# Turning the softmax probabilities by transposing DMAs in an attention and feed-forward layer on eight cores

## The chip, the cores and the metric

One Trainium2 chip, 8 cores. Each core works on half of the query rows of one of four sequences (two cores share a sequence, taking alternate blocks of 128 rows) and writes only its own rows. The metric is the device time in microseconds of the slowest core.

## The reference

`x` is 4 sequences of 8192 rows of 1024 numbers, and the attention is causal over the whole sequence:

```
q, k, v = x@Wq, x@Wk, x@Wv
attn    = softmax(causal(q@k.T) / 32)
x       = layernorm(x + (attn@v)@Wo)
H       = gelu((x@U1)@V1 + b1)          # 1024 -> 256 -> 4096
x       = layernorm(x + (H@U2)@V2 + b2) # 4096 -> 256 -> 1024
```

## The kernel before, in words

**Algebra.** The weights are multiplied first: M = Wq·Wkᵀ/32 and W = Wv·Wo. For a group of 512 own query rows the kernel computes Z = M·x (L572), scores = Z·xᵀ (L588), the row maxima on VectorE (DVE, L917), the exponentials on ScalarE (ACT, L792, written to `p_sb` with the query rows on the partitions), the sum of the key rows weighted by them (L620) and its product with W (L693, "wo"). Then come the residual and the first normalisation on DVE (L1047, L947, L955), the product with U1 (L724), V1 (L738) with gelu on ACT (L894), U2 (L746), V2 (L772) and the second normalisation.

**Groups and chunks.** There are NG = 8 groups. Group g sees 2g+2 chunks of 512 keys, the last two of them (2g and 2g+1) on the diagonal, where a tile j of 128 query rows takes only 128(j+1) keys. So score and sum cost the same matmuls: 32 of 512 columns for a full chunk, and 20 such for a diagonal one.

**Turning.** The weighted sum needs the probabilities with the keys on the partitions. In the kernel before, TensorE (PE) turns them: `turn_tile` (L598 to L605) transposes up to four 128x128 blocks of one (chunk, j) into a PSUM bank, ACT (odd j, L859) or DVE (even j, L935) copies the bank back to `p_sb`, after DVE has rescaled the block to the common row maximum (L928, which needs `fac`, L798, made after the last score tile of the row). The sum goes over output tiles e = 0..7 in two accumulator banks: e = 0 and 1 chunk by chunk while the chunks are turned, then e = 2..7 one after another, each over all chunks. The normalised rows are turned in the same way (L712, copied by ACT, L879) between the tiles of Z of the next group.

**Order of a group on PE before:** scores of chunks 1 to last; 8 turned tiles; for each chunk its e = 0, 1 and the turning of the chunk two ahead; e = 2..7; wo; Z tiles 0 to 5 of group g+1; the turned rows; Z tile 6; U1; Z tile 7; V1 and U2 interleaved (a U2 step follows V1 by three tiles); the first score chunk of group g+1; V2.

**Queues.** The order is written by hand for each engine, with counting semaphores. SP issues the loads in the order of their use: key chunks (L416) and value tiles (L422) share the five 1 MB slots of `x_ring`, and a load waits until the slot's last reader is done. POOL issues the casts from f32 inputs to bf16 copies in DRAM (`xtb`, L351, `xnb`, L354; two and one for each later group), computes each row's 1/sqrt(variance) (L385), and stores the output rows (L400); the casts of a group stand between its first and its second normalisation. Residual rows `xo` are loaded by SP after the output rows of the group before have been stored (`load_xo`, L469 to L473). PSUM: six banks are a ring that all other tiles go through in order, two are the accumulators.

Of the kernel before, what the change touches and what calls it, by code (L numbers as in the profile page):

```python
# [6 lines left out]
F32 = mybir.dt.float32  # L7
# [10 lines left out]
SLOTS = 5  # L18

# [11 lines left out]
def turn_order(g):  # L31

    n = 2 * g + 2
    first = [(c, j) for c in range(2) for j in range(3)] + [(c, 3) for c in range(2)]
    return first + [(c, j) for c in range(2, n) for j in range(4)]


def n_units(g):
    return (g + 4) // 4


def psum_numbers():


    ring, ring_out, acc, acc_out, count = {}, [], {}, [], {}

    def put(number, out, key, by):
        count[by] = count.get(by, 0) + 1
        number[key] = len(out)
        out.append((by, count[by]))  # L50

    def product(name, h, n_ring):
        for e in range(8):
            put(ring if e < n_ring else acc, ring_out if e < n_ring else acc_out, (name, h, e),
                name + ("_act" if e % 2 == 0 else "_dve"))

    def z(g, f):
        put(ring, ring_out, ("z", g, f), "z")

    def scores(g, ts):  # L60
        for t in ts:
            for j in range(4):
                put(ring, ring_out, ("s", g, t, j), "exp")

    def turned_x(g, c):
        for j in range(4):
            for h in range(2):
                put(ring, ring_out, ("xp", g, c, j, h), "xp_act" if h == 0 else "xp_dve")

    product("m", 0, RB)  # L70
    product("m", 1, RB)
    turned_x(0, 0)
    for f in range(6):
        z(0, f)
    turned_x(0, 1)
    for f in range(6, 8):
        z(0, f)
    scores(0, range(2))
    product("w", 0, 8)
    for g in range(NG):  # L80
        if g > 0:
            scores(g, range(1, 2 * g + 2))
        for c, j in turn_order(g):
            put(ring, ring_out, ("t", g, c, j), "turn_dve" if j % 2 == 0 else "turn_act")
        for e in range(8):
            put(acc, acc_out, ("av", g, e), "ot_act" if e % 2 == 0 else "ot_dve")
        if g == 0:
            product("w", 1, 8)
            turned_x(1, 0)
        for j in range(4):  # L90
            for h in range(2):
                put(ring, ring_out, ("wo", g, j, h), "x1")
        if g == 0:
            turned_x(1, 1)
        if g + 1 < NG:
            for f in range(6):
                z(g + 1, f)
        for j in range(4):
            for h in range(2):
                put(ring, ring_out, ("xt", g, j, h), "xt")  # L100
        if g + 1 < NG:
            z(g + 1, 6)
        for rc in range(2):
            put(ring, ring_out, ("p1", g, rc), "p1")
        if g + 1 < NG:
            z(g + 1, 7)
        for rc in range(2):
            put(acc, acc_out, ("q2", g, rc), "q2")
        for fc in range(32):
            put(ring, ring_out, ("h", g, fc), "gelu")  # L110
        if g + 1 < NG:
            scores(g + 1, range(1))
        for j in range(4):
            for h in range(2):
                put(ring, ring_out, ("f", g, j, h), "r2")
    return ring, ring_out, acc, acc_out


RING, RING_OUT, ACC, ACC_OUT = psum_numbers()
# [6 lines left out]
def stream_numbers():  # L126
# [4 lines left out]
    used = [("full", RING[("s", 1, 2, 3)] + 1)] + [("acc", ACC[("av", 1, 7)] + 1)] * 4  # L131
    for g in range(2, NG):
        for t, c in enumerate(score_chunks(g)):
            number[("s", g, t)] = len(used)
            used.append(("full", RING[("s", g, t, 3)] + 1))
        nu = n_units(g)
        order = [(e, u) for u in range(nu) for e in range(2)]
        order += [(e, u) for e in range(2, 8) for u in range(nu)]
        for e, u in order:
            number[("v", g, e, u)] = len(used)  # L140
            if u == nu - 1:
                used.append(("acc", ACC[("av", g, e)] + 1))
# [6 lines left out]
STREAM, USED = stream_numbers()  # L149

# [25 lines left out]
def build_program():  # L176
    nc = bass.Bass("TRN2", target_bir_lowering=False)

    xt_d = nc.dram_tensor("xt", [16, 128, 4096], F32, kind="ExternalInput")
    xn_d = nc.dram_tensor("xn", [8, 8, 128, 1024], F32, kind="ExternalInput")  # L180
# [17 lines left out]
    xnb = nc.dram_tensor("xnb", [8, 8, 128, 1024], BF16, kind="Internal")  # L198
    mscr = nc.dram_tensor("mscr", [128, 8192], BF16, kind="Internal")

    ctx = contextlib.ExitStack()
    with ctx:
        E = ctx.enter_context
        P = E(nc.sbuf_tensor("p_sb", [128, 32768], BF16))
# [5 lines left out]
        zt = E(nc.sbuf_tensor("zt", [128, 4096], BF16))  # L210
        ot = E(nc.sbuf_tensor("ot", [128, 4096], BF16))
        x1 = E(nc.sbuf_tensor("x1", [128, 4096], F32))
        q2_sb = E(nc.sbuf_tensor("q2_sb", [128, 1024], BF16))
# [24 lines left out]
        m_sb = P[:, 24576:32768]  # L238
        x16 = P[:, 0:4096]
        x1t = P[:, 4096:8192]  # L240
        p1_sb = P[:, 8192:9216]
        h_sb = P[:, 9216:13312]

        xt1 = 16384
        c1 = 8192
# [8 lines left out]
        s_full, s_acc, s_unit = S("full"), S("acc"), S("unit")  # L254
# [11 lines left out]
        d_ms, d_ml, d_xo, d_c1 = S("d_ms"), S("d_ml"), S("d_xo"), S("d_c1")  # L266
        d_out, d_last = S("d_out"), S("d_last")
# [6 lines left out]
        used_by = {"full": s_full, "acc": s_acc, "unit": s_unit}  # L274

        def blocks(c, j, n):

            return bass.AP(P, c * 2048 + j * 128, [[32768, 128], [512, n], [1, 128]])
# [52 lines left out]
        def turned_to(g, c, j, h):  # L331

            t, cols, at = (ring, SLOTS * 4096, 0) if g == 0 else (P, 32768, xt1)
            return bass.AP(t, at + c * 4096 + h * 2048 + j * 128, [[cols, 128], [512, 4], [1, 128]])

        def tile_full(eng, key):

            if key in RING:
                eng.wait_ge(s_full, RING[key] + 1)
                return ps[RING[key] % RB]  # L340
            eng.wait_ge(s_acc, ACC[key] + 1)
            return ps[RB + ACC[key] % 2]
# [4 lines left out]
        def _(g):  # L347
# [5 lines left out]
            def cast_xn(gg):  # L353
                g.dma_start(out=xnb.ap()[gg].rearrange("e k m -> (e k) m"),  # L354
                            in_=xn_d.ap()[gg].rearrange("e k m -> (e k) m")).then_inc(d_cn[gg], 16)
# [24 lines left out]
            cast_xn(0)  # L380
            cast_xn(1)
# [6 lines left out]
            for gi in range(NG):  # L388
                for j in range(4):
                    rstd_of(j, s_mv1, s_rs1, 4 * gi + j + 1)  # L390
                if gi + 2 < NG:
                    cast_xt(2 * gi + 4)
                    cast_xt(2 * gi + 5)
                    cast_xn(gi + 2)
                for j in range(4):
                    rstd_of(4 + j, s_mv2, s_rs2, 4 * gi + j + 1)
                if gi < NG - 1:
                    for j in range(4):
                        g.wait_ge(s_ln2, 4 * gi + j + 1)
                        g.dma_start(out=out_d.ap()[4 * gi + j],  # L400
                                    in_=x1[:, j * 1024:(j + 1) * 1024]).then_inc(d_out, 16)

        @blk.sync
        def _(s):
# [14 lines left out]
            def load_values(g, e, u):  # L419
                n, off = claim(("v", g, e, u))  # L420
                g0, g1 = 4 * u, min(4 * u + 4, g + 1)
                s.dma_start(  # L422
                    out=ring[:, off:off + (g1 - g0) * 1024].rearrange("p (g m) -> p g m", g=g1 - g0),
                    in_=xnb.ap()[g0:g1, e].rearrange("g k m -> k g m"),
                ).then_inc(d_slot[slot(n)], 16)
# [34 lines left out]
            s.wait_ge(out_of["m_act"], 8)  # L460
            s.wait_ge(out_of["m_dve"], 8)
            s.dma_start(out=mscr.ap()[:, :], in_=m_sb).then_inc(d_ms, 16)
            load_scores(1, 2)
            for c in range(2, 4):
# [3 lines left out]
            s.dma_start(out=P[:, c1:c1 + 4096], in_=xtb.ap()[1]).then_inc(d_c1, 16)  # L468

            def load_xo(g):  # L470
                s.wait_ge(d_out, 64 * g)
                for j in range(4):
                    s.dma_start(out=x1[:, j * 1024:(j + 1) * 1024],  # L473
                                in_=xo_d.ap()[4 * g + j]).then_inc(d_xo, 16)

            load_xo(1)
            for g in range(2, NG):
                nt = 2 * g + 2
                for t in range(nt):
                    load_scores(g, t)  # L480
                    if g == NG - 1 and t == 3:
                        s.wait_ge(d_ms, 16)
                        s.wait_ge(s_acc, ACC[("av", NG - 2, 7)] + 1)
                        s.dma_start(out=m_sb, in_=mscr.ap()[:, :]).then_inc(d_ml, 16)
                if g == 2:
                    for i in range(2):
                        s.wait_ge(d_cn[i], 16)
                s.wait_ge(d_cn[g], 16)
                nu = n_units(g)
                for u in range(nu):  # L490
                    for e in range(2):
                        load_values(g, e, u)
                for e in range(2, 8):
                    for u in range(nu):
# [644 lines left out]
```

## Time and profile before

| what | value |
|---|---|
| median of 3 runs | 1700.13 us |
| lowest and highest of the 3 | 1695.79 and 1967.97 us |
| profiled execution: span of the slowest core (core 2) | 1695.2 us |
| spans of the eight cores in it | 1687.4 to 1695.2 us |
| PE busy, share of the span | 1575.7 us, 93% |
| DVE, ACT busy | 40%, 37% |

The span runs from the first to the last instruction of the core. The page gives no other time for the profiled execution; the lowest of the runs stands 0.6 us above the span and the median 4.9 us above. A row of a group of instructions gives the shape, the count, the busy time, the mean of one and the idle time of the engine just before them. PE's matmuls overlap, so the pace of PE is read from the starts of successive rows of the timeline, not from the duration of one.

### The profile page before, as it was taken

To read this page: it belongs to the slowest core of one execution; us is meant where nothing else is said; L and a number is where in the kernel's file an instruction comes from. 1 tells how busy PE (TensorE), PEld (TensorE's weight loads), DVE (VectorE), ACT (ScalarE), POOL (GpSimd) and SP (SyncE) were. 2 spreads that over 40 slices of the span, in tenths; PEclk is the share of its full clock that TensorE was granted. 3 is DMA by queue.
4 is the path that set the end of the run, shared out by engine and by line. 5 is a ranking of instruction groups with operands and counts; after the bars stand their busy time and mean duration, and the time that the engine had idled before them with its cause. 6 is when DMAs were issued, how large, how long until landed. Compare 5 with 4: busy or idle time off the path is not lost.

```text
span 1695.2 us, 26259 instructions; the slowest of 8 cores (1687.4 to 1695.2 us)
## 1 busy us (share of the span) xinstructions
PE 1575.7 (93%) x8505; PEld 780.7 (46%) x8672; DVE 674.8 (40%) x1394; ACT 623.6 (37%) x1255; POOL 97.5 (6%) x137
## 2 busy tenths in 40 slices
PE   7888949999999999999999999999999999999985
PEld 2444424445444544454444454444454454454432
DVE  2435244172536251650525521453520535361053
ACT  3532621742355126440264420554420264441033
POOL 0111011010100010100101000110000001000000
PEclk9999979999999999999999999999999999999988
DMA  9899973845646546516755246645246215424301
GB/s 291 261 246 154 123 182 100 100 150 177 121 100 199 171 103 95 197 46 196 177 88 199 101 148 225 78 130 182 96 144 217 99 45 204 150 100 150 124 1 50
DMA packets 72046, 242.47 MB, mean 143 GB/s; under 512 B 4960, under 2 KB 10224, under 8 KB 61296
## 3 DMA queue, kind: packets, MB, share of 16 engines
q1 hardware_dynamic: 60320, 190.86, 33.5%
q0 software_dynamic: 11600, 49.93, 19.9%
q8 instruction: 80, 1.31, 0.3%
q14 instruction: 46, 0.38, 0.1%
HBM read 252.40 MB, written 52.43 MB: 180 GB/s over the span
## 4 chain that ended last, share of the span: by engine, by line
PE 88%; DMA 4%; issue 2%; ACT 2%; DVE 2%; DVEq 1%; SPq 0%; another core or an unknown queue 0%; ACTq 0%
PE ps L620 27%; PE ps L588 26%; PE ps L746 7%; PE ps L738 6%; PE ps L693 6%; PE ps L572 6%; PE ps L604 3%; DMA p_sb<-xtb 2%; PE ps L724 2%; PE ps L772 1%; PE ps L562 1%; DMA wf<-xo 1%; ACT p_sb L879 1%; PE ps L550 1%; DMA wf<-wkt 1%
## 5 line engine op out<-in xcount | busy, mean ns | idle before, releaser
L620 PE MATMUL ps<-p_sb,x_ring 128*128 128x512 bf16 (+3 forms) x2243 | 465.8, 362 | 12.6 <-ACT p_sb L859 4.0
L588 PE MATMUL ps<-x_ring,zt 128*128 128x512 bf16 (+2 forms) x2166 | 445.7, 362 | 2.3 <-ACT zt L782 0.4
L620 PEld LDWEIGHTS ps<-p_sb,x_ring 128*128 128x128 bf16 x2304 | 217.9, 98 | 236.6 <-issue 14.5
L588 PEld LDWEIGHTS ps<-x_ring,zt 128*128 128x128 bf16 x2208 | 211.4, 98 | 228.2 <-issue 0.5
L792 ACT ACTIVATE p_sb<-ps,nm 128x512 bf16<-128x512 f32 (+3 forms) x288 | 187.3, 651 | 283.8 <-DVE nm L917 283.7
L917 DVE TENSOR_REDUCE nm<-ps 128x1 f32<-128x512 f32 (+3 forms) x288 | 184.5, 645 | 214.1 <-PE ps L588 213.1
L894 ACT ACTIVATE p_sb<-ps,b_sb 128x512 bf16<-128x512 f32 x256 | 171.6, 688 | 37.4 <-PE ps L738 36.4
L1033 DVE CAST ot<-ps 128x512 bf16<-128x512 f32 x32 | 22.1, 692 | 344.0 <-PE ps L620 344.0
L746 PE MATMUL ps<-p_sb,wf 128*128 128x512 bf16 x501 | 146.3, 379 | 10.1 <-ACT p_sb L894 9.5
L738 PE MATMUL ps<-p_sb,wf 128*128 128x512 bf16 x502 | 146.3, 379 | 1.2 <-ACT p_sb L782 0.6
L385 POOL TENSOR_TENSOR rstd<-vpe,mhalf 128x1 f32<-128x1 f32 x64 | 47.6, 744 | 1461.6 <-DVE vpe L951 1461.6
L782 ACT ACTIVATE ot<-ps 128x512 bf16<-128x512 f32 x32 | 19.1, 597 | 289.5 <-PE ps L620 289.5
L1064 DVE CAST q_sb<-ps 128x512 bf16<-128x512 f32 x16 | 10.3, 686 | 289.3 <-PE ps L746 289.3
L859 ACT ACTIVATE p_sb<-ps 128x512 bf16<-128x512 bf16 (+1 forms) x144 | 77.2, 571 | 100.6 <-PE ps L604 100.2
L693 PE MATMUL ps<-wvo,ot 128*128 128x512 bf16 x498 | 110.4, 379 | 0.9 <-issue 0.2
L782 ACT ACTIVATE zt<-ps 128x512 bf16<-128x512 f32 x64 | 38.7, 605 | 194.0 <-PE ps L572 194.0
L572 PE MATMUL ps<-x_ring,p_sb 128*128 128x512 bf16 x436 | 98.8, 379 | 3.2 <-ACT x_ring L817 1.2
L604 PE MATMUL ps<-idb,p_sb 128*128 128x128 bf16 x1056 | 73.4, 220 | 19.8 <-DVE p_sb L928 16.4
L947 DVE BATCH_NORM_STATS2 bst<-x 128x6 f32<-128x512 f32 x128 | 82.4, 685 | 6.5 <-issue 0.9
L604 PEld LDWEIGHTS ps<-idb,p_sb 128*128 128x128 bf16 x1056 | 65.4, 98 | 39.0 <-issue 24.6
L746 PEld LDWEIGHTS ps<-p_sb,wf 128*128 128x128 bf16 x512 | 50.0, 98 | 72.0 <-issue 14.5
L928 DVE TENSOR_SCALAR p_sb<-p_sb,fac 128x512 bf16<-128x512 bf16 (+3 forms) x288 | 82.8, 337 | 0.1
(74 smaller groups left out, 980.0 us busy)
## 6 DMA issues: line engine op xcount, KB each, us to landing
x_ring<-xtb SPq DMA_DIRECT2D x67, 1024.0 KB, 5.7
x_ring<-xnb SPq DMA_DIRECT2D x48, 1024.0 KB, 5.4
x<-xo SPq DMA_DIRECT2D x32, 512.0 KB, 9.1
xnb<-xn POOLq DMA_DIRECT2D x8, 2048.0 KB, 37.8
out<-x POOLq DMA_DIRECT2D x28, 512.0 KB, 7.1
xtb<-xt POOLq DMA_DIRECT2D x12, 1024.0 KB, 22.7
x_ring<-xnb SPq DMA_DIRECT2D x16, 768.0 KB, 4.6
wf<-wvt SPq DMA_DIRECT2D x8, 512.0 KB, 17.7
```

Of the source, the lines that this page charges most:

```text
L572: mm = t.matmul(ps[b][:, :], m_sb[:, ec * 1024 + f * 128:ec * 1024 + (f + 1) * 128], xs[:, off + ec * 512:off + (ec + 1) * 512], start=(ec ...
L588: mm = t.matmul(ps[b][:, 0:w], zt[:, ec * 512 + j * 128:ec * 512 + (j + 1) * 128], xs[:, off + ec * 512:off + ec * 512 + w], start=(ec == ...
L604: mm = t.transpose(psb[b][:, k * 128:(k + 1) * 128], P[:, p0:p0 + 128], idb[:, :])
L620: mm = t.matmul(ps[b][:, q0:512], ring[:, off + k * step:off + k * step + 128], P[:, p0 + q0:p0 + 512], start=(c == 0 and k == 0), stop=(c ...
L693: mm = t.matmul(ps[b][:, :], ot[:, e * 512 + j * 128:e * 512 + (j + 1) * 128], wvo[:, e * 1024 + h * 512:e * 1024 + (h + 1) * 512], start= ...
L738: mm = t.matmul(ps[b][:, :], v1_sb[:, rc * 4096 + fc * 128:rc * 4096 + (fc + 1) * 128], p1_sb[:, rc * 512:(rc + 1) * 512], start=(rc == 0) ...
L746: mm = t.matmul(ps[b][:, :], u2_sb[:, fc * 256 + rc * 128:fc * 256 + (rc + 1) * 128], h_sb[:, (fc % 8) * 512:(fc % 8 + 1) * 512], start=(f ...
L792: sc.activation(blocks(c, j, w // 128), b[:, 0:w].rearrange("p (n k) -> p n k", k=128), AF.Exp, bias=nm[:, k:k + 1], scale=1.0, accum_out= ...
L894: sc.activation(h_sb[:, (fc % 8) * 512:(fc % 8 + 1) * 512], b[:, :], AF.Gelu_apprx_tanh, bias=b1_sb[:, fc:fc + 1]).then_inc(out_of["gelu"], 1)
L917: v.tensor_reduce(nm[:, k:k + 1], src[:, 0:width(g, c, j)], AX.X, ALU.max, negate=True).then_inc(s_nm, 1)
L928: v.tensor_scalar(pv, pv, fac[:, j * 16 + ti:j * 16 + ti + 1], None, ALU.mult).then_inc(s_scaled, 1)
L947: v.bn_stats(bst[:, j * 12 + h * 6:j * 12 + (h + 1) * 6], half(j, h))
```

## The change

- **Turning for groups 2 to 7** (`ON_TENSOR = (0, 1)` stay on PE): ACT writes the exponentials two chunks further on in `p_sb` (`SHIFT`; `p_sb` grows from 32768 to 36864 columns), DVE rescales them there, and SP issues a transposing DMA per full chunk (128x2048, 512 KB) and four per diagonal chunk into the place where the sum reads them. A turn waits for the turn two chunks before it, because it writes over that one's source.
- **Turned normalised rows**: the same by four DMAs for groups 2 to 6 (`X1_ON_TENSOR = (0, 1, 7)` stay on PE).
- **Order on PE**: wo; eight Z tiles; all scores of g+1 with U1 of g before its last two chunks; V1 and U2 of g; the weighted sum of g+1 chunk by chunk into eight accumulator banks, with the four V2 pieces of g between its first 17 steps (`sum_order`); wo.
- **Values** are loaded by chunk (1 MB), five before the turns, the others as chunks are used; `load_xo` stands after the load of chunk 8 or of the last one.
- **DVE**: the second normalisation of g follows the rescaling of g+1, row by row.
- **POOL**: the second normalisation's powers and the stores of g−1 come in group g, behind the casts of group g, which for groups 2 to 5 wait until the last two turns of g have landed. `xnb` of groups 0 and 1 is stored from SBUF by SP instead of cast, the copy of M in DRAM is halved, and the load of chunk 1 for group 1 (L468 before) waits for W instead of U2 of group 0.
- Gelu's output has 6 buffers instead of 8; `ot` shares `zt`, `q2` shares `p1`.

```diff
+HS = 6
+ON_TENSOR = (0, 1)
+X1_ON_TENSOR = (0, 1, 7)
+SHIFT = 2
+PW = 36864
...
+def sum_order(g):
+
+    steps, behind, at = [], [], 0
+    for c in range(2 * g + 2):
+        for e in range(8):
+            if e > 5 and at < 4:
+                behind.append(("sum", c, e))
+                continue
+            steps.append(("sum", c, e))
+            if at < 4 and len(steps) == 2 + 5 * at:
+                steps.append(("v2", at, None))
+                at += 1
+                if at == 4:
+                    steps += behind
+                    behind = []
+    return steps
...
             for gi in range(NG):
+                if gi > 0:
+                    if gi + 2 < NG:
+                        if gi not in ON_TENSOR:
+                            for c in (2 * gi, 2 * gi + 1):
+                                g.wait_ge(d_pt[c % 2], TURNED[(gi, c)])
+                        cast_xt(2 * gi + 4)
+                        cast_xt(2 * gi + 5)
+                        cast_xn(gi + 2)
+                    for j in range(4):
+                        rstd_of(4 + j, s_mv2, s_rs2, 4 * gi - 3 + j)
+                        if j > 0:
+                            g.wait_ge(s_ln2, 4 * gi - 4 + j)
+                            g.dma_start(out=out_d.ap()[4 * gi - 5 + j],
+                                        in_=x1[:, (j - 1) * 1024:j * 1024]).then_inc(d_out[j - 1], 16)
...
+            def turn_chunk(g, c):
+
+                s.wait_ge(s_scaled, SCALED[(g, c, 3)])
+                if c > 1:
+                    s.wait_ge(d_pt[c % 2], TURNED[(g, c - 2)])
+                for k in range(4) if c >= 2 * g else (0,):
+                    p0, w = c * 2048 + k * 640, (4 - k) * 128 if c >= 2 * g else 2048
+                    s.dma_start_transpose(
+                        out=P[:, p0:p0 + w].rearrange("p (n q) -> p n q", q=128),
+                        in_=P[:, p0 + SHIFT * 2048:p0 + SHIFT * 2048 + w]).then_inc(d_pt[c % 2], 16)
...
+                for c in range(5):
+                    load_values(g, c)
+                turned = 0
+                for c in range(5, nt):
+                    while turned < min(nt, 2 + 2 * c):
+                        turn_chunk(g, turned)
+                        turned += 1
+                    load_values(g, c)
+                    if c == min(nt - 1, 8):
+                        load_xo(g)
...
-            s.wait_ge(s_acc, ACC[("q2", 0, 1)] + 1)
+            s.wait_ge(s_full, FULL[("w", 1, 7)])
             s.dma_start(out=P[:, c1:c1 + 4096], in_=xtb.ap()[1]).then_inc(d_c1, 16)
...
                 if g > 0:
-                    for ti in range(1, nt):
+                    for ti in range(nt):
+                        if ti == nt - 2:
+                            narrow(g - 1)
                         score_tiles(g, ti)
+                        if ti == 0 and g - 1 in X1_ON_TENSOR:
+                            turned_x1(g - 1)
+                    ffn(g - 1)
...
+                else:
+                    for what, c, e in sum_order(g):
+                        if what == "v2":
+                            last_product(g - 1, c)
+                        else:
+                            if e == 0:
+                                t.wait_ge(d_pt[c % 2], TURNED[(g, c)])
+                            values_chunk(g, e, c)
...
+            def second_norm(g):
+                for j in range(4):
+                    for h in range(2):
+                        src = tile_full(v, ("f", g, j, h))
+                        v.tensor_tensor(half(j, h), src[:, :], half(j, h), ALU.add
+                                        ).then_inc(out_of["r2"], 1)
+                    statistics(j, 4 + j, s_mv2)
+                    if j > 0:
+                        ln2_out(g, j - 1)
+                ln2_out(g, 3)
...
+                else:
+                    for c, j in order:
+                        rescale(g, c, j)
+                    narrow_out(g - 1)
+                    second_norm(g - 1)
```

## Rows read from the trace of the kernel before

**Rows 1.** The page: busy time and share of each engine.

```profile
PE 1575.7 (93%) x8505; PEld 780.7 (46%) x8672; DVE 674.8 (40%) x1394; ACT 623.6 (37%) x1255; POOL 97.5 (6%) x137
```

**Rows 2.** The page: chain that ended last, by engine.

```profile
PE 88%; DMA 4%; issue 2%; ACT 2%; DVE 2%; DVEq 1%; SPq 0%; another core or an unknown queue 0%; ACTq 0%
```

**Rows 3.** Timeline of PE, group 6: start, length, line, count, idle before.

```profile
1212.33 1.71 PE L604 MATMUL ps<-idb,p_sb 128*128 128x128 bf16 x24 [1.50 <-DVE p_sb L928]
1214.86 0.68 PE L604 MATMUL ps<-idb,p_sb 128*128 128x128 bf16 x8 [0.83 <-DVE p_sb L928]
1218.02 1.06 PE L604 MATMUL ps<-idb,p_sb 128*128 128x128 bf16 x16
1218.91 1.89 PE L620 MATMUL ps<-p_sb,x_ring 128*128 128x512 bf16 x8
...
1318.61 11.60 PE L693 MATMUL ps<-wvo,ot 128*128 128x512 bf16 x52
```

**Rows 4.** Timeline of PE: first turned tile and start of wo, groups 2 and 7.

```profile
381.71 1.69 PE L604 MATMUL ps<-idb,p_sb 128*128 128x128 bf16 x24 [1.50 <-DVE p_sb L928]
...
427.20 13.11 PE L693 MATMUL ps<-wvo,ot 128*128 128x512 bf16 x58
...
1493.11 1.70 PE L604 MATMUL ps<-idb,p_sb 128*128 128x128 bf16 x24 [1.50 <-DVE p_sb L928]
...
1615.15 13.76 PE L693 MATMUL ps<-wvo,ot 128*128 128x512 bf16 x62
```

**Rows 5.** Timeline of PE, group 5's rows turned between Z tiles of group 6.

```profile
1065.30 10.52 PE L572 MATMUL ps<-x_ring,p_sb 128*128 128x512 bf16 x47
1075.65 2.36 PE L712 MATMUL ps<-idb,p_sb 128*128 128x128 bf16 x32
1080.68 3.61 PE L724 MATMUL ps<-p_sb,u_sb 128*128 128x512 bf16 x16 [0.67 <-ACT p_sb L879]
1085.86 1.89 PE L738 MATMUL ps<-p_sb,wf 128*128 128x512 bf16 x8
1088.96 0.59 PE L746 MATMUL ps<-p_sb,wf 128*128 128x512 bf16 x2 [1.22 <-ACT p_sb L894]
```

**Rows 6.** Groups by line: shapes, count, busy us, mean ns, idle before.

```profile
L928 DVE TENSOR_SCALAR p_sb<-p_sb,fac 128x512 bf16<-128x512 bf16 x240 | 71.7, 346 | 0.0
L894 ACT ACT_TABLE_LOAD x8 | 10.3, 1283 | 0.7 <-PE ps L738 0.6
L792 ACT ACTIVATE p_sb<-ps,nm 128x512 bf16<-128x512 f32 (+3 forms) x288 | 187.3, 651 | 283.8 <-DVE nm L917 283.7
L894 ACT ACTIVATE p_sb<-ps,b_sb 128x512 bf16<-128x512 f32 x256 | 171.6, 688 | 37.4 <-PE ps L738 36.4 <-PE ps L746 0.9
L917 DVE TENSOR_REDUCE nm<-ps 128x1 f32<-128x512 f32 (+3 forms) x288 | 184.5, 645 | 214.1 <-PE ps L588 213.1 <-remote 0.8 <-issue 0.3
L385 POOL TENSOR_TENSOR rstd<-vpe,mhalf 128x1 f32<-128x1 f32 x64 | 47.6, 744 | 1461.6 <-DVE vpe L951 1461.6
```

**Rows 7.** DMA issues: kind, count, KB each, median us from issue to landing.

```profile
x_ring<-xnb SPq DMA_DIRECT2D x48, 1024.0 KB, 5.4
x<-xo SPq DMA_DIRECT2D x32, 512.0 KB, 9.1
xnb<-xn POOLq DMA_DIRECT2D x8, 2048.0 KB, 37.8
x_ring<-xnb SPq DMA_DIRECT2D x8, 512.0 KB, 4.2
xtb<-p_sb SPq DMA_DIRECT2D x2, 1024.0 KB, 28.2
p_sb<-xtb SPq DMA_DIRECT2D x1, 1024.0 KB, 38.5
```

**Rows 8.** PE's longest wait: for whom, us in total, times, longest.

```profile
PE ps L588 <- DMA p_sb<-xtb: 18.3, 1, 18.3
```

**Rows 9.** Windows: busy us (count) of each engine, PE's clock, DMA share, GB/s.

```profile
85.00:237.00 152.00, 122.34 (x664) 61.38 (x675) 58.74 (x108) 58.03 (x103) 16.77 (x24) 0.91 1.03 174
```

More of the change, by code:

```diff
@@ L95, in psum_numbers @@
         if g + 1 < NG:
[L96 to L119, printed above, removed]
+            z(g + 1)
+    turned_x1(NG - 1)
+    narrow(NG - 1)
+    ffn(NG - 1)
+    last_product(NG - 1, "ring")
+    return bank, before, out, full
+BANK, BEFORE, OUT, FULL = psum_numbers()
 SCALED = {}
@@ L149, with turned_numbers @@
 STREAM, USED = stream_numbers()
+def turned_numbers():
+    landed, total = {}, [0, 0]
+    for g in range(NG):
+        if g not in ON_TENSOR:
+            for c in range(2 * g + 2):
+                total[c % 2] += 16 if c < 2 * g else 64
+                landed[(g, c)] = total[c % 2]
+    return landed
+TURNED = turned_numbers()
 def slot(n):
@@ L619, in values_chunk @@
                     p0 = c * 2048 + k * 512
[L620 removed]
+                    v0 = off + k * 1024 + e * 128
+                    mm = t.matmul(ps[b][:, q0:512], ring[:, v0:v0 + 128],
                                   P[:, p0 + q0:p0 + 512],
@@ new lines, in narrow @@
+            def narrow(g):
+                if g == 0:
+                    t.wait_ge(d_u1, 16 * 8)
+                for j in range(4):
+                    if g in X1_ON_TENSOR:
+                        emptied(("xt", g, j, 1))
+                    else:
+                        t.wait_ge(d_x1t[j], 16 * (g - 1))
+                for rc in range(2):
+                    b = claim(("p1", g, rc))
+                    for k in range(8):
+                        x0 = x1t_at(g) + k * 512
+                        mm = t.matmul(ps[b][:, :], u1_sb[:, k * 256 + rc * 128:k * 256 + (rc + 1) * 128],
+                                      P[:, x0:x0 + 512], start=(k == 0), stop=(k == 7))
+                    mm.then_inc(s_full, 1)
@@ new lines, in last_product @@
+            def last_product(g, j):
+                if g == 0 and j == 0:
+                    t.wait_ge(d_v2, 16 * 3)
+                for h in range(2):
+                    b = claim(("f", g, j, h))
+                    for rc in range(2):
+                        if j == 0 and h == 0:
+                            emptied(("q2", g, rc))
+                        mm = t.matmul(ps[b][:, :],
+                                      q2_sb[:, rc * 512 + j * 128:rc * 512 + (j + 1) * 128],
+                                      v2_sb[:, rc * 1024 + h * 512:rc * 1024 + (h + 1) * 512],
+                                      start=(rc == 0), stop=(rc == 1))
+                    mm.then_inc(s_full, 1)
@@ L715, in _ @@
-                if more:
-                    z_tile(g + 1, 6)
-                if g == 0:
-                    t.wait_ge(d_u1, 16 * 8)
-                for j in range(4):
-                    emptied(("xt", g, j, 1))
-                for rc in range(2):
-                    b = claim(("p1", g, rc))
-                    for k in range(8):
-                        mm = t.matmul(ps[b][:, :], u1_sb[:, k * 256 + rc * 128:k * 256 + (rc + 1) * 128],
-                                      x1t[:, k * 512:(k + 1) * 512], start=(k == 0), stop=(k == 7))
-                    mm.then_inc(s_full, 1)
@@ L778, in _ @@
+            narrow(NG - 1)
+            ffn(NG - 1)
+            for j in range(4):
+                last_product(NG - 1, j)
         @blk.scalar
```

571 lines of the change are left out of this document (299 added, 272 removed).

## Prediction

> **What bounds the kernel now.** I read the page's busy shares first, then its chain, then PE's timeline of one group, then the DMA issues. PE is busy 93% of the span [rows 1] and holds 88% of the chain that ended last [rows 2]; DVE and ACT are at 40% and 37%. So what counts is which PE work goes away and which gaps open in its row. Of the stretches in PE's row three are no products. Turned probabilities stand between the sum's matmuls, 16 transposes from 1218.02 to 1218.91, 0.0556 us each, and at the start of the stage PE waits for DVE's rescaling and ACT's copies, 1.50, 0.83 and more [rows 3]. The turned rows stand between Z tiles [rows 5]. And once, in group 1, PE waits 18.3 us for a load of keys [rows 8], in a stretch where the DMA share is full, 1.03, and PE's clock 0.91 [rows 9].
>
> **The turning, part by part.** The pace of a 512-column matmul comes from the Z tiles: 48 from 1065.30 to 1075.65, 0.2156 us each [rows 5]. The sum of group g has 64g+40 of them. In group 6 the scores end at 1212.33 − 1.50 = 1210.83 and wo starts at 1318.61 [rows 3]: 107.8 us for 424 matmuls that take 91.4, so 16.4 are overhead. In the same way group 2 has 46.99 − 36.2 = 10.8 and group 7 123.54 − 105.2 = 18.3 [rows 4]. Over the six groups the stages are 507.9 us long and the 1968 matmuls take 424.3: **83.6 us**, of which 984 transposes are 54.7 and stalls 28.9. All of it stands on PE's row and goes, if the turned chunks arrive in time.
>
> The turned rows: from Z to V1 are 1085.86 − 1065.30 = 20.56 us for 80 matmuls (17.25), so 3.3 of overhead per group [rows 5]. Five groups lose it and two only the wait before U1, 0.67: **17.2 us**. U1 comes a whole stage of scores after the normalisation, which hides the four DMAs; even at the 38.5 us of the slowest row [rows 7] group 3's six score chunks ahead of U1, 36 us, would nearly do.
>
> What is late next: V1 and U2 now follow the last scores at once. ACT must finish the last exponential (DVE's maximum 0.645, ACT's 0.651 and a small one), load the gelu table (1.283) and do the first gelu (0.688) [rows 6], some 3.9 us with hand-overs, while PE has four V1 tiles, 1.7 us. A gap of 2.2 us against 1.22 before [rows 5], seven times: 7. The first score tile is only 128 columns wide and waits for the last Z tile's copy, about 0.3 seven times: 2. The sum's first tiles wait some 0.5 for the copy of U2's result, six times: 3. Together **−12 us**. Rescaling takes 0.346 a block [rows 6], 64 blocks at most 22 us, beside 29.8 us of V1 and U2. The second normalisation beside the sum has DVE work of some 4 us per row (an estimate from the nine instructions of a row) against five steps of four matmuls, 4.3 us, between two V2 pieces. Fewer gelu buffers cost nothing: PE needs 0.86 us per tile, ACT 0.688. Eight accumulators are emptied as the last chunk ends them, one per 0.54 us by two engines, beside wo's first seven matmuls.
>
> Group 1: the load that cost 18.3 us is issued about 146 instead of 198, but is needed by about 182 instead of 218, behind stores that took 28.2 us, in a stretch where such a load took 38.5 [rows 7]. Landing between 175 and 213, I take 190: 10 gained, with −13 and +18 as ends. Two us go to ACT, which copies all turned tiles of group 1, and five to its residual rows, loaded later: **+3**.
>
> **What no row shows: a transposing DMA.** Let T be the time per full chunk of 512 KB; a diagonal one counts 0.625, so group g needs (2g+1.25)T. Counted from the end of the scores, the first chunk is rescaled at about 2.7. V1 and U2 take 128 matmuls and the gap, 29.8; PE can run 17 steps of the sum and three V2 pieces, to 47.0, before the fourth V2 piece needs a bank that DVE empties only after its first normalised row. That row needs POOL's power (0.744 [rows 6]), and POOL first waits for the last turns of the group and issues the casts. With some 4.5 us (an estimate) for casts, power, row and add, groups 2 to 5 stall PE by 2.7 + (2g+1.25)T + 4.5 − 47.0: group 5 from T = 3.5, group 4 from 4.3, group 3 from 5.5. In groups 6 and 7 SP queues the sixth value load behind twelve turns; it lands at 2.7 + 12T + 5.4 [rows 7] and is needed at 29.8 + 176 matmuls = 67.7, so these stall from T = 5.
>
> From below T is bounded by what a second half MB adds to a load, 5.4 − 4.2 = 1.2 us; from above by the casts' 37.8 us for 2 MB, 9.5 per half MB, and the 9.1 of a residual row [rows 7]. I take 4.2, the row of equal size on the same queue, although two turns may be in flight. Then group 5 stalls **8 us** and the others none. Below nothing is excluded: a DMA can't shorten PE's matmuls.
>
> The sum: 83.6 + 17.2 − 12 + 3 − 8 = 84 us off the span of 1695.2, so 1611. The median of the runs stands 4.9 above that span; I carry that over: **1616 us**.
>
> The Trainium skill, page "DMA: Bandwidth & Descriptors", section "Latency and other measured facts", gives 261 GB/s for a transposing DMA; by it T would be 2.0 us, an estimate that no run here shows yet, the term of 8 would vanish and the sum be 1608.
>
> **Rivals.**
> *B, the turns are the bound.* The transposing DMA is slower than a load of equal size, and from T = 3.5 on the sum waits for it, by POOL in groups 2 to 5 and by SP's blocked value loads in 6 and 7. For it: no row shows such a DMA, and the DMA kinds here differ by a factor of eight per half MB [rows 7]. Against it: after group 1 the DMA engines are not full, V1 and U2 give 28 us, and the first five value chunks are there before. Priced at 9.1 us: groups 2 to 5 stall 8 + 26 + 44 + 63, groups 6 and 7 65 each, 272 in all: 1700 − 92 + 272 = 1880. It gives back the whole gain of 92 from T = 6.1, and is 2% slower from 6.7.
> The Trainium skill, page "VectorE: DVE Perf Modes", section "The three transpose paths", gives 1309 ns for one 128x128 turned by a DMA; one after another a chunk's 16 blocks would be 20.9 us, an estimate, and the outcome would be B's, far out. No run here shows yet whether blocks overlap.
>
> *C, the turns arrive, but the stores don't.* The output rows of g−1 are now stored during the sum of g, behind the casts of the same POOL queue, and the residual rows are loaded after them. Three casts issued together end 37.8 us later [rows 7]. In group 2 they start at about 27, end at 65, and the first residual row is there at about 76 with the sum's wo reading at 72: a few us, and group 3 has 5 more of slack. If loads beside them stretch the casts by half, to 57, group 2 waits 23, 3 18, 4 12 and 5 7, with some 7 more in group 1: 67, so 1616 + 67 = 1683, within 2%. For it: POOL's order is, and I take its queue to be served in order, which no row shows. Against it: few loads run beside the casts, since SP waits with them.
>
> *D, it doesn't do what it says:* not so; 984 of 1056 transposes leave PE's program whatever else happens, and PE has no slack.
>
> **How the numbers follow.** Forecast 0.74, B 0.14, C 0.12. The forecast alone spans 1590 (no stall, the load in time, the smaller gaps gone) to 1650 (T = 5.3). Of B two thirds lie beyond 6.7 us, one third between; of C under half is still faster by 2%. A measurement of this kernel can tell about 2%, 34 us, from no change: faster than 1666 with 0.74 + 0.05 = 0.79, within 2% 0.11, slower 0.10. The range of 1590 to 1690 holds C and B to T = 6; B's far end is left out.
>
> **What would show it.** The turn stage of groups 2 to 7 without L604 and with matmuls every 0.2156 us from the end of U2 to wo; 72 transposes of probabilities left; a gap of 2 to 2.5 us at the first U2 step; no wait of 18.3 in group 1, at most 10 in its place; PE's clock unchanged. Wrong would be: a PE wait of tens of us for a transposing DMA or for DVE in the middle of a sum (B), or DVE's residual add waiting for `xo` while wo stands (C); T is read from the issues of the turns.

## The result, and the profile after

The changed kernel takes **1707.6 us** (median of 6 runs, 1701.23 to 1710.49) against 1695.9 (median of 5) for the kernel before on the same chip: a ratio of 1.0058 [1.004, 1.0076], no change by the 2% that can be told. The forecast was 1616. Slow runs (one die at a lower granted clock and over 1% longer, or over 1.5% above the kernel's fastest run) are left out, here and below.

The page of the changed kernel: the span, the busy times, the chain that ended last by engine, and the row of the weighted sum.

```profile
span 1699.7 us, 23120 instructions; the slowest of 8 cores (1639.7 to 1699.7 us)
PE 1526.0 (90%) x7528; PEld 717.3 (42%) x7528; DVE 636.4 (37%) x1254; ACT 535.2 (31%) x1089; POOL 98.4 (6%) x135
...
PE 79%; DMA 11%; another core or an unknown queue 2%; ACT 2%; SPq 2%; DVE 1%; issue 1%; DVEq 1%; POOL 0%; POOLq 0%; ACTq 0%
...
L741 PE MATMUL ps<-p_sb,x_ring 128*128 128x512 bf16 (+3 forms) x2304 | 474.1, 367 | 49.8 <-DMA x_ring<-xnb 44.0
```

Against [rows 1, 2] PE has 1144 weight loads fewer (8672 and 7528: 984 turned probabilities and 160 turned rows) and 50 us less to do, with some matmuls missing from the first trace (8505 listed). But its share of the chain fell from 88 to 79% and the DMAs' rose from 4 to 11%. In the sum PE now stands 44.0 us waiting for the value loads. The spans of the cores show a second new thing:

```profile
core 0: 1656.2 us, clock 0.967
core 1: 1699.7 us, clock 0.958
core 2: 1644.6 us, clock 0.970
core 3: 1697.4 us, clock 0.957
core 4: 1699.4 us, clock 0.958
core 5: 1652.2 us, clock 0.972
core 6: 1687.6 us, clock 0.960
core 7: 1639.7 us, clock 0.972
```

Before, all eight lay within 8 us. Now one core of each pair that shares a sequence is 43 to 53 us ahead of the other. The faster cores did gain 36 to 51 us on their own spans in the kernel before; the metric is the slowest. What PE waits for on core 1 (in total, times, longest):

```profile
PE ps L741 <- DMA x_ring<-xnb: 44.0, 4, 13.4
PE ps L710 <- DMA p_sb<-xtb: 38.5, 1, 38.5
PE ps L672 <- ACT p_sb L959: 18.2, 3, 12.6
PE ps L795 <- ACT h_sb L1018: 17.2, 7, 2.7
PE ps L741 <- DVE x L1132: 4.6, 6, 2.0
```

The first line, core by core from 0 to 7, is 6.9, 44.0, 0.6, 31.8, 37.9, 6.0, 33.0 and 0.8: it tells the slow core of a pair from the fast one. The second, the key load of group 1, is 30 to 41 on every core and stands where the 18.3 of [rows 8] stood. PE's row at the key load, in group 4, where part of the first line comes from, and in group 6, which issues no casts:

```profile
231.05 9.11 PE L710 MATMUL ps<-p_sb,zt_ot 128*128 128x512 bf16 x32 [38.53 <-DMA p_sb<-xtb]
...
787.36 22.61 PE L741 MATMUL ps<-p_sb,x_ring 128*128 128x512 bf16 x104 [0.51 <-DVE x L1132]
823.33 32.43 PE L741 MATMUL ps<-p_sb,x_ring 128*128 128x512 bf16 x160 [13.36 <-DMA x_ring<-xnb]
...
1248.47 1.89 PE L741 MATMUL ps<-p_sb,x_ring 128*128 128x512 bf16 x8
...
1264.68 79.65 PE L741 MATMUL ps<-p_sb,x_ring 128*128 128x512 bf16 x392 [0.51 <-DVE x L1132]
1344.17 13.98 PE L908 MATMUL ps<-wvo,zt_ot 128*128 128x512 bf16 x64
```

In group 6 the sum runs without a break to wo: what the turning by DMA was to give is there. In group 4 the same sum stops for 13.36 us. Beside it, what POOL and SP issue at that time:

```profile
779.16 1.05 POOL L436 DMA_DIRECT2D xtb<-xt  x2 [115.44 <-DMA p_sb<-p_sb]
780.20 0.51 POOL L439 DMA_DIRECT2D xnb<-xn  x1
...
789.38 29.92 SPq L515 DMA_DIRECT2D x_ring<-xnb  x4
...
1219.20 33.59 SPq L526 DMA_TRANSPOSE p_sb<-p_sb  x12
```

The casts wait until the turns of group 4 have landed and start at 779. Ten us later SP issues the first of four value loads into them. What released it shows in the chain that ended last:

```profile
787.36 1.90 PE ps L741 x8
789.38 33.82 DMA x_ring<-xnb
823.33 32.43 PE ps L741 x160
```

The load waited for its slot, which is free when PE has done the last product with the first value chunk. A value load that lands 5 to 6 us after its issue elsewhere lands after 34 here. Groups 2, 3 and 5 do the same: the casts start 3 us before to 14 us after the sum does, the sixth value load is issued 10 to 21 us after the casts, and the value cast lands 31 to 42 us after its issue.

### The profile page after: what moved, and what is told of

Read it like the earlier page. It is cut to its first block, busy times and chain, and to the rows that moved or that the text cites. A ratio compares the mean times of both kernels' runs of the same rounds, so it can differ in the third digit from the quotient of the medians.

```text
span 1699.7 us, 23120 instructions; the slowest of 8 cores (1639.7 to 1699.7 us)
## 1 busy us (share of the span) xinstructions
PE 1526.0 (90%) x7528; PEld 717.3 (42%) x7528; DVE 636.4 (37%) x1254; ACT 535.2 (31%) x1089; POOL 98.4 (6%) x135
## 3 DMA queue, kind: packets, MB, share of 16 engines
q1 hardware_dynamic: 212544, 230.45, 47.3%
## 4 chain that ended last, share of the span: by engine, by line
PE 79%; DMA 11%; another core or an unknown queue 2%; ACT 2%; SPq 2%; DVE 1%; issue 1%; DVEq 1%; POOL 0%; POOLq 0%; ACTq 0%
PE ps L710 27%; PE ps L741 22%; DMA x_ring<-xnb 7%; PE ps L694 7%; PE ps L908 7%; PE ps L795 6%; PE ps L787 6%; PE ps L774 2%; PE ps L684 1%; DMA p_sb<-p_sb 1%; DMA wf<-xo 1%; SPq L526 1%; PE ps L820 1%; DMA x_ring<-wqt 1%
## 5 line engine op out<-in xcount | busy, mean ns | idle before, releaser
L710 PE MATMUL ps<-x_ring,zt_ot 128*128 128x512 bf16 (+3 forms) x2208 | 448.0, 363 | 2.8 <-ACT zt_ot L930 2.7
L710 PEld LDWEIGHTS ps<-x_ring,zt_ot 128*128 128x128 bf16 x2208 | 210.7, 98 | 230.8 <-issue 4.0
L930 ACT ACTIVATE zt_ot<-ps 128x512 bf16<-128x512 f32 x96 | 57.3, 597 | 686.7 <-PE ps L741 522.7
L1018 ACT ACTIVATE h_sb<-ps,b_sb 128x512 bf16<-128x512 f32 x256 | 171.8, 688 | 41.5 <-PE ps L787 39.9
L795 PE MATMUL ps<-h_sb,wf 128*128 128x512 bf16 x512 | 150.2, 383 | 17.2 <-ACT h_sb L1018 17.2
L787 PE MATMUL ps<-p_q,wf 128*128 128x512 bf16 x512 | 150.4, 383 | 0.6 <-ACT p_q L930 0.6
L908 PE MATMUL ps<-wvo,zt_ot 128*128 128x512 bf16 x512 | 111.8, 379 | 0.0
L795 PEld LDWEIGHTS ps<-h_sb,wf 128*128 128x128 bf16 x512 | 50.5, 99 | 80.9 <-issue 24.4
L787 PEld LDWEIGHTS ps<-p_q,wf 128*128 128x128 bf16 x512 | 50.5, 99 | 61.7 <-issue 3.3
L940 ACT ACTIVATION_READ_ACCUMULATOR p_sb<-ps,nm 128x1 f32 x288 | 55.9, 194 | 0.0
```

The costliest lines, as they stand in the source:

```text
L710: mm = t.matmul(ps[b][:, 0:w], zt[:, ec * 512 + j * 128:ec * 512 + (j + 1) * 128], xs[:, off + ec * 512:off + ec * 512 + w], start=(ec == ...
L787: mm = t.matmul(ps[b][:, :], v1_sb[:, rc * 4096 + fc * 128:rc * 4096 + (fc + 1) * 128], p1_sb[:, rc * 512:(rc + 1) * 512], start=(rc == 0) ...
L795: mm = t.matmul(ps[b][:, :], u2_sb[:, fc * 256 + rc * 128:fc * 256 + (rc + 1) * 128], h_sb[:, (fc % HS) * 512:(fc % HS + 1) * 512], start= ...
L908: mm = t.matmul(ps[b][:, :], ot[:, e * 512 + j * 128:e * 512 + (j + 1) * 128], wvo[:, e * 1024 + h * 512:e * 1024 + (h + 1) * 512], start= ...
L940: sc.activation(rows(g, c, j, w // 128), b[:, 0:w].rearrange("p (n k) -> p n k", k=128), AF.Exp, bias=nm[:, k:k + 1], scale=1.0, accum_out ...
L1018: sc.activation(h_sb[:, (fc % HS) * 512:(fc % HS + 1) * 512], b[:, :], AF.Gelu_apprx_tanh, bias=b1_sb[:, fc:fc + 1]).then_inc(out_of["gelu ...
```

## The experiments

The expectations use M for "value loads wait because the casts run beside them" and R1 for "the turns themselves are what slows the loads".

**1. Casts of groups 2 to 5 behind the first normalisation.**

```diff
-                    if gi + 2 < NG:
+                    if gi + 2 < NG and not 2 <= gi <= 7:
...
                 for j in range(4):
                     rstd_of(j, s_mv1, s_rs1, 4 * gi + j + 1)
+                if 2 <= gi <= 7 and gi + 2 < NG:
+                    cast_xt(2 * gi + 4)
+                    cast_xt(2 * gi + 5)
+                    cast_xn(gi + 2)
```

> The casts of groups 2 to 5 are issued after the first normalisation of the group, as in the kernel before; all else is as in the changed kernel. Theory M (the value loads starve beside the casts, on one core of each pair): the 44 us of waits for value loads in the sums go, the slowest core ends some 35 to 45 us earlier, about 1665 us, and the cores of a pair come within 15 us of each other. Rival R1 (the transposing DMAs, issued in the same queue, hold the value loads up): nothing changes, 1700 to 1710 us, waits of 11 to 13 us at the sixth value chunk stay. Rival R2 (the cores have too little DMA for the casts wherever they stand): the waits move to the score loads, 1690 to 1705 us.

Measured: 1664.0 us, ratio 0.9808 [0.9724, 0.9891]. PE waits for no value load on any core; the key load of group 1 keeps its 30 to 40. The gain over the changed kernel, 43.6, is near the 44.0 of core 1's first line. The cores of a pair still end 15 to 21 us apart, where M had 15 at most.

**2. Only the casts of group 1 behind the first normalisation** (the same edit with 1 for both bounds).

> Only the casts that the changed kernel issues at the start of group 1 (two key chunks and the values of group 3) come later, after the first normalisation of group 1. Theory M (group 1's key load starves beside two batches of casts): the load that took 77.6 us to land takes about 40, PE's wait for it falls from 38.5 us to under 15, the time to about 1680 us. Rival R3 (the load is held by the stores issued ahead of it in SP's own queue): the wait stays over 30 us and the time at 1700 to 1710 us.

Measured: 1675.9 us, 0.9856 [0.9788, 0.9924]. The key load lands after 46.4 us instead of 77.6 and PE waits 2.5 to 9.0 for it, so R3 falls; the value loads are as late as before. PE's waits on core 2, the slowest:

```profile
PE ps L745 <- DMA x_ring<-xnb: 52.2, 4, 16.8
...
PE ps L714 <- DMA p_sb<-xtb: 7.3, 1, 7.3
```

**3. Turns as plain copies**, everything else as in the changed kernel.

```diff
-                    s.dma_start_transpose(
-                        out=P[:, p0:p0 + w].rearrange("p (n q) -> p n q", q=128),
+                    s.dma_start(
+                        out=P[:, p0:p0 + w],
```

> The transposing DMAs of the probabilities are replaced by plain DMAs of the same size between the same places, so the probabilities are not turned for groups 2 to 7; everything else is as in the changed kernel. Theory M: the turns are hidden behind V1 and U2, so plain copies, even if they take 2 us in place of about 3.1 each, leave the time within 1%, 1695 to 1712 us, and the waits for value loads stay at some 40 us on the slow cores. Rival R1 (turns and their small packets hold the value loads up): those waits go, about 1660 us.

Measured: 1667.0 us, 0.9809 [0.9754, 0.9864]; PE's waits for value loads fell to at most 11.2. That spoke for R1 and against M. But a full chunk's plain copy lands after 3.1 us (median) and its turn after 5.0 (median of twelve in group 6), so POOL's casts started 15 to 2 us ahead of the sum on core 1, and not 3 ahead to 14 behind it. Two things had changed; experiment 6 parts them.

**4. V1 and U2 of group 0 ahead of group 1's last score chunk**, the one that needs the late key load (the same edit in PE's, ACT's and PSUM's order).

```diff
                         if ti == nt - 2:
                             narrow(g - 1)
+                        if g == 1 and ti == nt - 1:
+                            ffn(g - 1)
                         score_tiles(g, ti)
...
-                    ffn(g - 1)
+                    if g > 1:
+                        ffn(g - 1)
```

> In group 1 alone V1 and U2 of group 0 come before the last score chunk again, the one whose keys arrive late; all else is as in the changed kernel. Theory M (the order of group 1 moved 30 us of PE work from before this load to behind it): the wait of 38.5 us falls to about 8, the time by 25 to 30 us, to about 1680 us. Rival (the stretch is bound by DMA anyway, something later waits instead): the time stays within 8 us of 1707 us.

Measured: 1683.7 us, 0.9903 [0.9861, 0.9945]. The wait for the key load is 1 to 9 us: PE has 28 us of other work in its place. On cores 3 and 7 the value loads now cost 57.4 and 55.6, so part of the gain was lost again.

**5. Experiments 1 and 2 together** (all casts behind the normalisation).

> Both moves of casts together: those issued in groups 1 to 5 all come after the group's first normalisation. Theory M (two separate places where loads starve beside casts, group 1's keys and the sums' values): the gains add up, 1630 to 1640 us, PE's wait for group 1's keys under 12 us and none for values. Rival (they share one cause, a core's lag against its neighbour on the pair, so that one move already brings most): 1650 to 1665 us.

Measured: 1634.9 us, 0.9611 [0.9554, 0.9669]. Alone the two had gained 43.6 and 31.7 on the changed kernel, together 72.7 (in the ratios to the kernel before on the same chip 0.025, 0.020 and 0.045), so they are two separate losses. PE's waits for value loads are gone; on core 7 it now waits 15.3 for score loads.

**6. Plain copies, with POOL's casts held back to near where they stood in the changed kernel** (the edit of experiment 3, and this one).

```diff
                                 g.wait_ge(d_pt[c % 2], TURNED[(gi, c)])
+                            g.wait_ge(s_full, FULL[("f", gi - 1, (0, 0, 1, 2)[gi - 2], 0)])
```

> Plain copies in place of the turns once more (the probabilities of groups 2 to 7 are not turned), but the casts of groups 2 to 5 are held further, until PE has done a V2 tile, so that they start about 2, 2, 6 and 11 us into the sum, near the -3, 2, 8 and 14 of the changed kernel; with plain copies alone they started 12 to 4 us before it. Theory M (what counts is when the casts run, the turns only set that moment): the waits for value loads come back to 25 to 50 us on one core of a pair and the time to 1695 to 1710 us. Rival R1 (the transposing DMAs themselves slow the value loads): the waits stay near the 10 us and the time near the 1668 us of the plain copies.

Measured: 1711.5 us, 1.0086 [1.0044, 1.0129]. On core 0, the slowest, the casts start 3, 3, 7 and 12 us into the sum, and the waits are back without a single transposing DMA of probabilities:

```profile
PE ps L742 <- DMA x_ring<-xnb: 51.2, 4, 17.1
PE ps L711 <- DMA p_sb<-xtb: 37.0, 1, 37.0
```

R1 falls. On the slow core of a pair the time of the casts decides, and 11 to 18 us of it make the difference between 1667.0 and 1711.5.

**7. Experiments 4 and 5 together.**

> All casts after the first normalisation of their group, and V1 and U2 of group 0 before the last score chunk of group 1. Theory M: no PE wait over 6 us for a DMA after the first 60 us, 1620 to 1635 us, near the 1616 us that were forecast; the cores of a pair within 12 us of each other. Rival (score loads now starve beside the casts): over 1645 us.

Measured: 1626.9 us, 0.9563 [0.9495, 0.963]. PE waits up to 13.7 us for score loads, which now run beside the casts, and the cores of a pair end 14 to 20 us apart; M had allowed 6 and 12.

**8. Experiment 7 with plain copies for the turns.**

> The same as the run with casts late and V1 early, with plain copies in place of the turns (the probabilities of groups 2 to 7 are not turned). Theory M (the turns, about 3.1 us per full chunk, lie fully beside V1, U2 and the sum): the same time as its partner within 8 us. Rival B (the turns are still on the path somewhere): at least 15 us less than its partner.

Measured: 1625.6 and 1627.5 us, within 2 us of experiment 7. With the casts out of the way the turns cost nothing that the time shows.

**9. Experiment 4, and all casts at the start of wo** (POOL waits for the sum's last tile).

```diff
-                    if gi + 2 < NG:
+                    if False:
...
+                if gi > 0 and gi + 2 < NG:
+                    g.wait_ge(s_full, FULL[("av", gi, 7)])
+                    cast_xt(2 * gi + 4)
+                    cast_xt(2 * gi + 5)
+                    cast_xn(gi + 2)
                 for j in range(4):
                     rstd_of(j, s_mv1, s_rs1, 4 * gi + j + 1)
```

> As the run with casts late and V1 early, but the casts of groups 1 to 5 are issued when the last tile of the sum is full, some 16 us earlier, at the start of wo. Theory M: the casts then run beside wo and Z, which load little, and end before the scores need the sixth key chunk: the 4 to 14 us of waits for score loads on one core of a pair fall under 4 us, and the slowest core ends 5 to 10 us earlier than in that run, 1615 to 1622 us. Rival (the casts now delay the residual rows or the first key chunks): the same as that run or up to 15 us more.

Measured: **1620.6 us** (1616.1 to 1625.7), 0.9543 [0.951, 0.9576], the fastest of all. The page's busy times and chain, and its waits on core 4, the slowest at 1617.4:

```profile
PE 1507.7 (93%) x7384; PEld 716.4 (44%) x7528; DVE 636.6 (39%) x1254; ACT 535.7 (33%) x1089; POOL 97.8 (6%) x135
...
PE 89%; DMA 2%; ACT 2%; issue 2%; DVE 2%; DVEq 1%; SPq 0%; another core or an unknown queue 0%; POOLq 0%; ACTq 0%
...
PE ps L680 <- ACT p_sb L970: 21.6, 3, 12.9
PE ps L803 <- ACT h_sb L1029: 16.9, 7, 2.7
...
PE ps L718 <- DMA x_ring<-xtb: 5.9, 1, 5.9
```

The DMAs' share of the chain is down to 2% (4% in the kernel before), and the eight cores lie between 1599.6 and 1617.4. One wait for score loads, 5.9, is above the 4 that M allowed.

**10. Only the value cast moved** behind the normalisation in groups 2 to 5; the two key casts, 2 MB, stay beside the sum.

```diff
-                        cast_xn(gi + 2)
+                        if gi == 1:
+                            cast_xn(gi + 2)
...
+                if gi > 1 and gi + 2 < NG:
+                    cast_xn(gi + 2)
```

> The changed kernel with the casts of groups 2 to 5 split: the two key chunks stay where the change put them, the value cast (half of the bytes) comes after the first normalisation. Theory M in its plain form (a load waits until the casts in flight are through): the casts beside the sum end about 18 us earlier, so the waits for value loads fall from 44 us on the slowest core to under 10, the time to about 1668 to 1675 us. Rival (any cast beside the sum costs the same): the waits stay over 25 us.

Measured: 1656.7 us, 0.9752 [0.9734, 0.9769], below M's range; PE waits at most 4.8 us for value loads, and 36.6 to 41.3 for the key load of group 1. So half of the casts can stay beside the sum. On core 1 the two key casts land after some 18 us, about when the first of the value loads are issued; in the changed kernel the value cast behind them ran on to 31 to 42. Whether a value cast alone at this place would do as little was not tried.

**11. Experiment 7 once more**, on the chip of 9 and 10.

> The run with casts late and V1 early once more, on the chip of the two others of this call: 1620 to 1635 us by every theory; it is the yardstick for the casts at wo.

Measured: 1638.6 us, 0.9642 [0.9609, 0.9675]: above the 1620 to 1635 expected and 12 us above the same kernel's 1626.9 on the other chip. Experiment 9 is 18 us better on the same chip.

**12. The same value loads in a quarter of the packets.** What happens between casts and loads is seen in the queues' packets, the pieces in which the trace lists a queue's bytes (queue, packets, MB, share of 16 engines' time; q0 carries POOL's DMAs, q1 SP's). The changed kernel, core 1: from 163 to 223 us, with the key load in flight, and from 799 to 814, with the value loads in flight:

```profile
q0 software_dynamic: 262, 6.19, 91.9%
q1 hardware_dynamic: 259, 1.95, 10.9%
...
q0 software_dynamic: 56, 1.68, 82.4%
q1 hardware_dynamic: 58, 0.12, 4.4%
```

Both queues move the same number of packets, while a packet of the casts is 30 KB in the second stretch (1.68 MB / 56) and holds an engine for 3.5 us (82.4% of 15 us of 16 engines, over 56), and one of the value loads is 2 KB and takes 0.18 us. So a load that needs 32 packets on each engine gets 3.6 in 15 us. The Trainium skill, page "DMA: Bandwidth & Descriptors", section "Queues, rings and completion order", says that an engine takes turns between its queues and changes only at the end of a packet; the trace agrees, 56 to 58 and 262 to 259. It goes on so as the casts run out and POOL's packets get small: from 814 to 819 they are 3.5 KB (316 packets, 1.12 MB), and SP's get 320 packets and 0.66 MB in these 5 us.

```diff
-                                "(k p) m -> p k m", p=128)).then_inc(d_slot[slot(n)], 16)
+                                "(p k) m -> p k m", k=4)).then_inc(d_slot[slot(n)], 16)
...
-        xn = np.ascontiguousarray(keys).reshape(8, 1024, 1024)
+        xn = np.ascontiguousarray(
+            keys.reshape(16, 4, 128, 1024).transpose(0, 2, 1, 3)).reshape(8, 1024, 1024)
```

> The changed kernel with one thing altered: within a chunk of 512 keys the f32 input of the values and the bf16 copy lie with the four rows of one partition behind each other, so that a value load takes 8 KB in one piece per partition (four rows of 2 KB before) and the same 1 MB moves in fewer packets. Order on every queue, the casts and all counts are as in the changed kernel. Theory P (the two queues of an engine take turns packet by packet, so a load costs its number of packets times the time of a cast packet, about 1.2 us on one engine): with packets of 4 to 8 KB, as the score loads have, 8 to 16 per engine instead of 32, a value load beside casts lands in 10 to 20 us instead of 33, PE's waits for value loads in groups 2 to 5 fall from 44.0 on the slowest core to under 12, as in the kernel without the casts there, and the time is 1665 +- 12; the key load in group 1 is not touched and its wait of 30 to 41 stays. Rival S (casts and loads share bytes per second, of the engines or of the memory that two cores have in common): the bytes are the same, loads beside casts still take 28 us and more, the waits stay over 25 us on one core of each pair, and the time is 1700 to 1715.

Measured: 1684.6 and 1687.1 us, against a median of 1696.0 for the kernel before, some 0.994 (from two runs, without an interval). SP's queue moved 185664 packets instead of 212544, which is 384 fewer for each of 66 value loads and 4 stores. The result lies between both expectations. Core 0, from 789 to 804 us, and its waits:

```profile
q0 software_dynamic: 73, 1.87, 89.7%
q1 hardware_dynamic: 74, 0.61, 15.0%
...
PE ps L710 <- DMA p_sb<-xtb: 35.7, 1, 35.7
PE ps L741 <- DMA x_ring<-xnb: 25.7, 4, 10.6
```

Packet for packet again, 73 to 74, but now 0.61 MB in 15 us instead of 0.12: so the count of packets, not the bytes, sets the load's share. P's time was wrong since I took 1.2 us per cast packet, a mean from 779 to 819 that mixed in the small packets behind the casts. At 74 packets in 15 us the 128 of one load need 26 us (it landed after 29), so it still ends with the casts, and the waits on the slow cores fall only to 19 to 27 us.

## Why the prediction was wrong

What it said of PE's own work held. The 984 transposes are gone and cost nothing in their place; from 1248 to 1344 us of group 6 PE does 440 matmuls of sum and V2 in 95.7 us, 0.2175 each against the 0.2156 of [rows 5]. The gap at the first U2 step is 2.39 us in group 6 and 2.53 in group 1, 17.2 over all groups against 9.5 before: 7.7 for the 7 foreseen. T was read as 33.59 us for 12 chunks, 2.8 us against 4.2 assumed. But a diagonal chunk, counted as 0.625 of a full one, took twice as long: SP's turns of groups 2 to 5 took 22.84, 28.30, 33.97 and 39.96 us, which leaves some 5.8 for each diagonal chunk with its four small turns. For group 5 the two misses partly cancel, 40 us of turning against 47 assumed, and the stall of 8 became two DVE waits of 2.99 and 1.99; that this came near is in part luck, since by the formula a T of 2.8 gives none. Rival B falls with experiment 8. The Trainium skill, page "VectorE: DVE Perf Modes", section "The three transpose paths", gives 1309 ns for one 128x128 block turned by a DMA; a chunk's 16 one after another would be 20.9 us, an estimate. The trace has 2.8, so at that figure they don't run one after another. By the 261 GB/s that the Trainium skill gives, page "DMA: Bandwidth & Descriptors", section "Latency and other measured facts", T would be 2.0, an estimate; the trace gives 512 KB in 2.8 us, some 187 GB/s, an estimate from issues that wait for one another.

Two slips in its arithmetic change little: the wait of 0.67 is in the sum once and not twice, and 65 us each for groups 6 and 7 in rival B are 50 by the formula given there.

Two steps failed. The span came out 88.7 us above the forecast's 1611, and these two make 74 of it.

- **"Landing between 175 and 213, I take 190: 10 gained."** The key load, issued at 153, landed at 231, outside the bounds, and PE waited 38.5 instead of some 8: **+30**. I had taken 37 us from issue to landing, near the 38.5 of [rows 7]; here two sets of casts, issued at 131 and 152, ran in front of it and beside it, and it took 77.6, packet for packet with them. Experiment 2, without the second set, brought the wait to 2.5 to 9, where the forecast had put it.
- **"Few loads run beside the casts, since SP waits with them"** in rival C, and no term at all for the value loads in the sums of groups 2 to 5. The change keeps the casts until the last turns have landed. SP doesn't wait with them: it is done with the turns, and its next value loads wait only until PE gives a slot of the ring free, 18 to 25 us into the sum. That is 10 to 21 us after the casts began, and these run for 31 to 42: **+44**. Rival C looked at this very place, and priced only the cast that becomes longer and the stores behind it. What became longer was the load, from 5 to 6 us to between 27 and 34 in the four groups. Experiments 1, 6 and 10 show it.

Of the remaining 15 us, 6.7 are a later start (wo of group 0 at 132.75 instead of 126.06, behind ACT's copies). The sign "PE's clock unchanged" failed too: 0.958 on core 1 against 0.979 to 0.984 before. PE's granted clock was at its lower level, 0.50 or 1.2 GHz, while PE stood waiting, and 0.77 to 0.97 on the mean of the stretches that followed (us of the stretch, busy us of PE, PEld, DVE, ACT and POOL, PE's clock, DMA share, GB/s):

```profile
231.00:240.00 9.00, 8.95 (x33) 3.60 (x33) 2.55 (x6) 2.60 (x8) 0.00 (x0) 0.77 0.90 240
...
814.00:823.00 9.00, 0.00 (x0) 0.00 (x0) 0.00 (x0) 0.00 (x0) 0.00 (x0) 0.50 0.96 333
...
823.00:856.00 33.00, 32.67 (x162) 15.86 (x163) 2.21 (x4) 2.39 (x4) 0.00 (x0) 0.91 0.87 318
```

The 32 matmuls behind the key load and the sums of groups 2 to 5 took some 14 us more than their waits and 0.2156 per matmul make, an estimate; in group 6, at a clock of 1.00, the same reckoning leaves 0.3. The shorter stall of group 5 takes 3 back, and about 3 more are not traced.

Experiment 9 bears the account out: with both collisions out of the way it ran in 1620.6 us with a span of 1617.4, against 1616 and 1611, and with a clock of 0.981. The sum had the gain right, within some us that partly cancel, and left out two prices.

Open: why one core of a pair loses far more than the other. On core 0 the casts start at the same place, 3 us before to 11 us after the start of the sum, and PE waits 6.9 in all. Core 7's value cast in group 4 landed after 24.3 us and core 1's after 36.3, with the same program; what the other core moved in that time was not varied.

## What to carry to other kernels

When a change holds a large DMA back until some event, list every load that other queues issue while it runs, whatever releases them, and count packets, not bytes: beside a queue of 30 KB packets, a load in 2 KB pieces got one packet for each of them. Move casts to where nothing needs a load soon, or give PE other work ahead of the load (here casts at the start of wo and V1 early, 87 us less than the change as made). A forecast that has the bounded engine's work right can still lose all of it to two waits, one priced too low and one without a term.

## What the runs showed of the hardware

- SP's and POOL's DMAs shared the engines packet for packet (56 to 58, 262 to 259, 73 to 74), so a 1 MB load of 2 KB rows took 27 to 34 us beside casts of 24 to 30 KB packets and 5 to 6 elsewhere.
- A transposing DMA of 128x2048 bf16 inside SBUF took 2.8 us in a row of twelve, 5.0 (median) from issue to landing; a plain copy of the same bytes landed after 3.1. Four turns of 32 to 128 KB, a diagonal chunk of 320 KB in all, took some 5.8 (an estimate from the turns of groups 2 to 5).
- Two cores with the same program on one sequence ended 30 to 57 us apart in each of the six runs of the changed kernel, and either of the pair could be the slow one.
- A wait of PE cost more than itself: its granted clock was 0.50 while it stood from 814 to 823 us and 0.91 on the mean of the 33 us behind it.
